# Moving the probability scaling ahead of the next tile's maxima, with a third probability buffer and a halved weight staging buffer

## The diff under test

The scaling of unit g-1 (formerly `stage_b_scales`, called after `stage_a(g)`) becomes the end of `stage_b_dve(g-1)`, called before `stage_a(g)`. The probability tile gets three buffers instead of two, so the exponentials of a unit wait for the transposes of three units ago. The staging buffer of the output weight is halved, and the weight comes in eight loads and casts instead of four.

```diff
-            wo_f = sb(p23_es, f"woF{b}", [128, 2048], F32, side="right")
+            wo_f = sb(p23_es, f"woF{b}", [128, 1024], F32, side="right")
             ptil = [sb(p23_es, f"pt{b}_{p}", [128, T], BF16, side="right")
-                    for p in range(2)]
+                    for p in range(3)]
...
-            for j in range(4):
-                S.dma("sync", wo_f.ap().rearrange("p (c f) -> p c f", f=1024),
-                      d_woutT.rearrange("(c p) f -> p c f", p=128)[:, 2 * j:2 * j + 2, :],
+            for j in range(8):
+                S.dma("sync", wo_f.ap(),
+                      d_woutT.rearrange("(c p) f -> p c f", p=128)[:, j, :],
                       wait=[("s_vmm", n_vmm), ("s_wocast", S.now("s_wocast"))],
                       inc="s_wold")
                 S.add("vector",
                       lambda e, j=j: e.tensor_copy(
-                          woutT_b.ap()[:, 2048 * j:2048 * j + 2048], wo_f.ap()),
+                          woutT_b.ap()[:, 1024 * j:1024 * j + 1024], wo_f.ap()),
                       wait=[("s_wold", S.now("s_wold"))], inc="s_wocast")
...
+                p3 = i % 3
+                r["p3"] = p3
                 wt0 = []
                 if i >= 2:
-                    wt0 += [("s_psc", rec[i - 2]["psc"]),
-                            ("s_ptT", rec[i - 2]["ptT"])]
+                    wt0 += [("s_psc", rec[i - 2]["psc"])]
+                if i >= 3:
+                    wt0 += [("s_ptT", rec[i - 3]["ptT"])]
...
                 rec[i]["lrec"] = S.now("s_lrec")
-
-            def stage_b_scales(i):
-                tt, hh = units[i]
-                par, ns, widths = rec[i]["par"], rec[i]["ns"], rec[i]["widths"]
-                doff = widths[-1] - 128
-                ml = mxl[par]
                 psc0 = S.now("s_psc")
...
+                p3 = rec[i]["p3"]
                 for mi, (po, pw) in enumerate(parts):
                     wt = [("s_lrec", rec[i]["lrec"])] if mi == 0 else []
                     S.add("vector",
-                          lambda e, ml=ml, mi=mi, po=po, pw=pw, par=par:
+                          lambda e, ml=ml, mi=mi, po=po, pw=pw, p3=p3:
                           e.tensor_scalar(
-                              ptil[par].ap()[:, po:po + pw],
-                              ptil[par].ap()[:, po:po + pw],
+                              ptil[p3].ap()[:, po:po + pw],
+                              ptil[p3].ap()[:, po:po + pw],
                               ml.ap()[:, 18 + mi:19 + mi], None, ALU.mult),
                           wait=wt, inc="s_psc")
...
                 if 1 <= g < NU + 1:
-                    stage_b_scales(g - 1)
                     stage_b(g - 1)
```

More of the change, by code:

```diff
@@ L730, in stage_a @@
                                 lambda e, ml=ml, s_=s_, bk=bk, w_=widths[s_],
-                                par=par, mi=mi: e.activation(
-                                    out=ptil[par].ap()[:, SPW * s_:
-                                                       SPW * s_ + w_],
+                                p3=p3, mi=mi: e.activation(
+                                    out=ptil[p3].ap()[:, SPW * s_:
+                                                      SPW * s_ + w_],
                                     in_=pb[bk][0:128, 0:w_], func=AF.Exp,
@@ L744, in stage_a @@
                     cnt = S.add("scalar",
-                                lambda e, ml=ml, lb=lb, doff=doff, par=par,
+                                lambda e, ml=ml, lb=lb, doff=doff, p3=p3,
                                 mi=mi, dbase=dbase: e.activation(
-                                    out=ptil[par].ap()[:, dbase:dbase + doff],
+                                    out=ptil[p3].ap()[:, dbase:dbase + doff],
                                     in_=pb[lb][0:128, 0:doff], func=AF.Exp,
@@ L755, in stage_a @@
                 S.add("scalar",
-                      lambda e, ml=ml, sc_=sc_, par=par, mi=mi,
+                      lambda e, ml=ml, sc_=sc_, p3=p3, mi=mi,
                       dbase=dbase, doff=doff: e.activation(
-                          out=ptil[par].ap()[:, dbase + doff:
-                                             dbase + doff + 128],
+                          out=ptil[p3].ap()[:, dbase + doff:
+                                            dbase + doff + 128],
                           in_=sc_.ap(), func=AF.Exp,
@@ L848, in stage_b @@
                         S.add("tensor",
-                              lambda e, bank=bank, j=j, s_=s_, par=par:
-                              e.transpose(
+                              lambda e, bank=bank, j=j, s_=s_,
+                              p3=rec[i]["p3"]: e.transpose(
                                   bank[0:128, 128 * j:128 * j + 128],
-                                  ptil[par].ap()[:, SPW * s_ + 128 * j:
-                                                 SPW * s_ + 128 * j + 128],
+                                  ptil[p3].ap()[:, SPW * s_ + 128 * j:
+                                                SPW * s_ + 128 * j + 128],
                                   ident.ap()),
```

## The computation

```python
x = x + attn(layernorm(x))
x = x + ffn(layernorm(x))

def attn(x):
    q, k, v = split(x @ w_qkv.T + b_qkv)      # 16 heads of 64
    q, k = rope(q, k)
    scores = q @ k.T / sqrt(64), causal mask
    return softmax(scores) @ v @ w_out.T + b_out

def ffn(x):                                    # complex linear map, weights unfolded from two factors
    xr, xi = split(x, 2)
    return concat(xr @ Wr.T - xi @ Wi.T + br, xr @ Wi.T + xi @ Wr.T + bi)
```

## Baseline

| | before |
|---|---|
| time, median of 3 runs | 4734.36 us (4733.13 to 4740.36) |
| profiled execution, its own time | 4763.91 us |
| its span, slowest core | 4762.3 us |
| TensorE matmul busy | 3028.5 us (64%) |
| VectorE busy | 2664.4 us (56%) |
| ScalarE busy | 1937.0 us (41%) |
| chain that ended last | TensorE 43%, VectorE 30%, issue 15%, ScalarE 6%, DMA 4% |
| transposes (L850), idle before, for the scale (L821) | 731.4 us |
| span maxima (L679), idle before, for scores (L652) | 569.4 us |

### One profiled run, no edit

How to read it: one execution, slowest core, us unless ns; L and a number is a source line. 1 busy time by engine, 2 the same in 40 slices (tenths; PEclk the granted TensorE clock), 3 DMA queues, 4 the chain that set the end, 5 groups by cost and what they waited for, 6 DMA issues and landing times.

```text
span 4762.3 us, 68548 instructions; the slowest of 8 cores (4720.7 to 4762.3 us)
## 1 busy us (share of the span) xinstructions
PE 3028.5 (64%) x15058; PEld 1530.3 (32%) x15058; DVE 2664.4 (56%) x9667; ACT 1937.0 (41%) x5448; POOL 149.7 (3%) x292
## 2 busy tenths in 40 slices
PE   3235634567777788886642555356777778888665
PEld 1012321233344444442211223123334444444222
DVE  4345547676666666662224553766666666666322
ACT  0120014455566666661113000445556666666211
POOL 0000000000000000000000000000000000000000
PEclk9997765555555555556665777555555555555667
DMA  0221110000000000001122111000000000000111
GB/s 3 66 62 36 36 50 3 3 3 3 2 2 2 2 2 2 2 11 49 53 75 75 36 36 58 4 3 3 3 2 2 2 2 2 2 2 2 42 52 49
DMA packets 76956, 101.15 MB, mean 21 GB/s; under 512 B 7780, under 2 KB 61172, under 8 KB 75543
## 3 DMA queue, kind: packets, MB, share of 16 engines
q1 hardware_dynamic: 63768, 75.78, 5.2%
q0 software_dynamic: 12800, 20.99, 1.3%
HBM read 75.77 MB, written 16.78 MB: 19 GB/s over the span
## 4 chain that ended last, share of the span: by engine, by line
PE 43%; DVE 30%; issue 15%; ACT 6%; DMA 4%; DVEq 2%; ACTq 0%; SPq 0%; POOL 0%; POOLq 0%
PE pb L652 18%; PE pb L850 10%; PE pb L1072 4%; DVE pt L821 4%; ACT ptT L862 3%; DVE scd L687 3%; DVE mxl L701 3%; PE pb L978 3%; PE pb L570 3%; DVE mxl L679 2%; PE pb L510 2%; DMA wbf<-wqkvT 2%; DVE mxl L708 2%; DVE mxl L713 2%; DVEq L115 2%
## 5 line engine op out<-in xcount | busy, mean ns | idle before, releaser
L850 PE MATMUL pb<-identS,pt 128*128 128x128 bf16 x4352 | 594.1, 302 | 852.8 <-DVE pt L821 731.4
L679 DVE TENSOR_REDUCE mxl<-pb 128x1 f32<-128x512 f32 x768 | 530.8, 692 | 569.6 <-PE pb L652 569.4
L862 ACT ACTIVATE ptT<-pb 128x512 bf16<-128x512 bf16 (+3 forms) x1280 | 627.0, 531 | 521.6 <-PE pb L850 516.2
L850 PEld LDWEIGHTS pb<-identS,pt 128*128 128x128 bf16 x4352 | 396.0, 130 | 1042.9 <-issue 1021.5
L731 ACT ACTIVATE pt<-pb,mxl 128x512 bf16<-128x512 f32 x768 | 527.5, 687 | 483.8 <-DVE mxl L679 457.0
L652 PE MATMUL pb<-KO,QO 32*128 32x512 bf16 (+3 forms) x1280 | 713.2, 565 | 0.0
L652 PE MATMUL pb<-KE,QE 32*128 32x512 bf16 (+3 forms) x1280 | 708.8, 554 | 0.0
L884 PE MATMUL pb<-ptT,V 128*64 128x128 bf16 x4352 | 565.8, 313 | 24.0 <-ACT ptT L862 17.9
L884 PEld LDWEIGHTS pb<-ptT,V 128*64 128x64 bf16 x4352 | 448.0, 168 | 293.5 <-issue 293.2
L757 ACT ACTIVATE pt<-scd,mxl 128x128 bf16<-128x128 f32 x512 | 200.7, 392 | 770.0 <-DVE mxl L701 769.9
L821 DVE TENSOR_SCALAR pt<-pt,mxl 128x512 bf16<-128x512 bf16 (+3 forms) x1664 | 407.8, 304 | 2.5 <-issue 2.2
(11 more groups left out here) (94 smaller groups left out, 3199.7 us busy)
## 6 DMA issues: line engine op xcount, KB each, us to landing
xtinS<-x SPq DMA_DIRECT2D x64, 512.0 KB, 3.8
wbf<-wqkvT SPq DMA_DIRECT2D x48, 512.0 KB, 3.9
y<-x3b POOLq DMA_DIRECT2D x32, 512.0 KB, 2.9
woF<-woutT SPq DMA_DIRECT2D x8, 1024.0 KB, 4.8
On<-ost POOLq DMA_DIRECT2D x256, 16.0 KB, 1.7
t_th_sin_hi<-th_sin_hi SPq DMA_DIRECT2D x2, 1024.0 KB, 7.2
t_th_sin_lo<-th_sin_lo SPq DMA_DIRECT2D x2, 1024.0 KB, 10.7
t_th_cos_hi<-th_cos_hi SPq DMA_DIRECT2D x2, 1024.0 KB, 13.3
```

Source lines behind the costliest of these rows:

```text
L679: w_=widths[s_]: e.reduce_max(ml.ap()[:, mi:mi + 1], pb[bk][0:128, 0:w_], AX.X, negate=True),
L850: e.transpose(bank[0:128, 128 * j:128 * j + 128], ptil[par].ap()[:, SPW * s_ + 128 * j: SPW * s_ + 128 * j + 128], ident.ap()),
L862: e.activation(out=ptT[par].ap()[:, SPW * s_:SPW * s_ + w_], in_=bank[0:128, 0:w_], func=AF.Copy),
```

## A guess before measuring

On long rows it took waits between engines, no full engine, to bound the step: 7.74 us, to become about 6.8, VectorE alone about 6.5. Two times (-100 - 10 + 17 + 15), about -156 us, gave 4580 us, range 4490 to 4690.

## Timing with the edit

The edit saved 5.7% of the run time.

The changed kernel takes 4463.48 us (4460.11 to 4472.18) against 4734.16 us: a ratio of 0.9429, 95% interval 0.9419 to 0.944.

What follows compares the result with a forecast made beforehand.

Steps and rivals of the forecast that it cites:

- the long-row term: Attention loop, rows of three and four spans: 0.5 to 0.9 us saved per step, 128 steps, about 100 us a sequence.
- The chain in the one tile: Attention step of 7.74 us on long rows: evicting, transposing the rest and bringing the first score gives about 6.8 us.
- Rows of two spans: Attention loop, rows of two spans: 0 to 0.3 us saved per step, about 10 us a sequence.
- The shortest rows: Attention loop, shortest rows: scaling in series on VectorE, 0.3 us more per step, 64 steps, about 17 us a sequence.
- The loads: Output weight: eight loads of 5.0 us against four of 6.3 us, about 15 us more a sequence.
- the third buffer by itself: Probability tile in the attention loop: a third buffer alone loosens only a wait that was not last; no size given.
- The rival: Attention loop: serial scale makes VectorE the limit on long rows, no gain there, about 4800 us; slower given 0.09.

## Afterwards

### Why the forecast had the way right and the size too small

**The main cause is the place of the scaling in VectorE's order.** With nothing but the scaling moved ahead of the next unit's maxima the kernel took 4442.94 us, against 4734 us before and 4463 us for the whole change. In the old order the transposes of a unit (one query tile of one head) waited on TensorE for a scaling that stood behind the maxima of the following unit on VectorE; that delayed their evictions, the remaining transposes and the next scores, for which VectorE then waited. In the new order the scaling is done while VectorE would have waited for scores. The transposes' wait for it fell from 731 to 244 us in all, and from 121.9 to 0.2 us on tiles 8 to 15 of the first sequence; the maxima's wait for scores fell from 569 to 50 us.

**The step that failed is the size of the long-row term.** The forecast put 0.5 to 0.9 us a step (a step is one unit) on rows of three and four spans of at most 512 keys, tiles 8 to 15, 128 steps and about 100 us a sequence; they gave 133 us (62 on tiles 8 to 11, 71 on tiles 12 to 15), 1.04 us a step. Of the 33 us that were missing, about 13 are waits and about 20 are TensorE's clock.

- The chain in the one tile that the forecast had worked out was nearly right: 6.8 us a step forecast, 6.63 us measured in tile 12, 7.74 us before. ScalarE's factor exponential, which the forecast had put ahead of the first eviction, started where forecast, 3.88 us after the first maximum; the eviction followed it at 4.08 us.
- The forecast then scaled that step's gain, 0.94 us, down to 0.5 to 0.9 us for all long rows, without working out tiles 8 to 11. With the order moved in tiles 8 to 11 alone, 128 steps in both sequences, the kernel was 123 us faster: 0.96 us a step, above the whole range, at an unchanged clock of 0.50.
- The forecast had no term for TensorE's clock. On tiles 14 and 15 it rose in bursts (last section), worth about 20 us a sequence. This is an estimate from rows at either level; no run separated it. Without it tiles 12 to 15 gained about 51 us, 0.8 us a step, which is what the forecast had given them.

**Rows of two spans gained more too.** Tile 3 (one full span) was counted among the losers and tiles 4 to 7 were given 10 us; together tiles 3 to 7 gained 23 us a sequence. In the kernel before VectorE waited for scores there (0.72 us ahead of a maximum in tile 5), so part of the serial scaling had a gap to fill.

**The shortest rows lost what was forecast.** 0.3 us a step was right on tiles 0 to 2 (the forecast's 17 us for 64 steps should by its own figure have been 19): they took 13 us more a sequence, and putting only these back into the old order gave 23.7 us in all. VectorE had next to no wait for scores on tiles 0 and 1 (0.3 us in both together) and some on tile 2, which lost least. The scaling used to fill the wait for ScalarE's factor and now stands in series: that wait on tiles 0 to 2 grew from 3.0 to 14.7 us.

**The loads were priced too high.** The output weight comes in eight loads and casts instead of four; the forecast was 15 us more a sequence, in two sequences 30 us. Third buffer and eight loads without the new order cost 17 us in all; by the trace the loads and casts alone would be 25 us, and why the runs show less stays open. The forecast had taken 4.32 us of waiting for a load of half the bytes, from another weight of that size; it was 3.99 us. That the third buffer by itself is worth nothing agrees with the runs: the order alone, with two buffers, has the full gain, and with the third buffer in the old order the loop of the first sequence took 1461.6 us against 1461.4 us.

The sum by these measurements, a sequence: +13 - 23 - 133 + 9 (half of 17) = -134 us, twice -268 us, against -271 us measured. Of the 56 us a sequence by which the forecast (-78) fell short, 33 are the long rows, 17 tiles 3 to 7 and 6 the loads.

**The rival did not come about.** It had the serial scaling make VectorE the limit on long rows, with no gain there and about 4800 us. VectorE did become nearly the limit: in tile 12 the scaling ends at 1662.36 us and the next maximum starts at 1662.46 us, with no wait for scores. But that limit lies at 6.63 us a step, below the old 7.74 us.

### What to carry to other kernels

In a software-pipelined loop, follow an in-order engine's queue for work of the previous unit that stands behind work of the current one while another engine waits for it; moving it forward is hidden where the engine waits later in the step, and stands in series where it does not (here 0.33 us a step on tile 0, for a scaling of 0.26 us). Work out the step for each size class of the loop before summing, since here the same move lost 0.3 us a step on the shortest rows and gained about 1 us on three spans. A buffer added beside such a move deserves a run of its own: here no gain of it showed, and together with the smaller loads that made room for it it cost 17 us.

### What was not expected of the hardware

In the kernel before, on the core of its page, the granted clock was 0.50 (1.2 GHz) through all of the attention loop. In the kernel after it rose on the last tiles. Tiles 12 to 15 of the first sequence, then two single steps of tile 14 and one of tile 15 (stretches as above):

```profile
1562.00:1666.10 104.10, 93.79 (x536) 54.89 (x537) 79.79 (x272) 75.08 (x207) 4.13 (x8) 0.53 0.01 3
1666.10:1778.27 112.17, 104.69 (x575) 59.17 (x573) 85.31 (x305) 83.18 (x241) 4.13 (x8) 0.50 0.01 3
1778.27:1887.80 109.53, 93.67 (x608) 54.35 (x608) 86.25 (x304) 84.88 (x241) 4.13 (x8) 0.66 0.01 3
1887.80:1996.52 108.72, 94.44 (x607) 54.68 (x606) 84.28 (x285) 84.42 (x226) 4.13 (x8) 0.65 0.01 2
...
1791.40:1798.85 7.45, 6.98 (x40) 3.93 (x38) 5.56 (x19) 5.49 (x16) 0.52 (x1) 0.50 0.02 4
1798.85:1805.17 6.32, 5.17 (x48) 3.28 (x46) 5.24 (x20) 5.09 (x16) 0.00 (x0) 0.85 0.01 1
1938.12:1945.99 7.87, 7.40 (x42) 4.14 (x40) 5.72 (x19) 5.80 (x16) 0.00 (x0) 0.50 0.01 2
```

Tile 13 in the kernel before:

```profile
1746.30:1871.04 124.74, 105.52 (x574) 59.32 (x574) 81.96 (x304) 83.55 (x241) 4.13 (x8) 0.50 0.01 2
```

The clock went up and down between its two levels within one tile (a figure between 0.50 and 1 is the mean of a stretch that has both): a step of 7.45 us at 0.50 is followed by one of 6.32 us at 0.85. Had all 16 steps of tile 14 taken 7.45 us, it would have lasted 119.2 us instead of 109.5 us; a step of tile 15 at 0.50 took 7.87 us against 7.25 us on average over 15 steps, 9 us more. Together that is the estimate of about 20 us a sequence. Just before, in tile 13, TensorE had been busy for 104.69 of 112.17 us at 0.50; in the kernel before, tile 13 had 105.52 of 124.74 us.

The Trainium skill, TensorE: Matmul & The Clock Gate, Part 1, says that "the default state is throttled, and activity releases the throttle". The rise on tiles 14 and 15, behind the busier tile 13, fits that; but tile 13 itself stayed at 0.50 after a short rise in tile 12 (0.53), and the rows here do not show what decided either.
